# Layer 0 values as three reduced-precision products, masked keys held for half the heads, and a new written-out order

## Chip, cores and metric

The kernel runs on one NeuronCore of a Trainium2 chip. The metric is the device time of one execution, in microseconds. Lower is better.

## The reference, cut to what matters

Sixty-four batches of a residual stream x (256 tokens of 256 columns) pass through two layers, each with gated cross attention over a context of 120 tokens and a gated feed-forward part:

```python
x = x + tanh(g_xattn[0]) * attention0(layernorm(x), ctx)   # 16 heads of 64, keys and values from ctx @ Wk.T, ctx @ Wv.T
x = x + tanh(g_ffn[0])   * experts0(layernorm(x))          # softmax gate with a threshold, 8 experts of 256x256, all computed
x = x + tanh(g_xattn[1]) * attention1(layernorm(x), ctx)   # 16 heads of 16
x = x + tanh(g_ffn[1])   * experts1(layernorm(x))          # routed experts over 512 tokens
```

In this kernel the last part is computed for the first 512 tokens (two batches), after all the others. The reference's routing covers those tokens only.

## The kernel before, in words

All tensors have 128 partitions. Work is cut into small steps named by stage: `n_*` (load, layer norm, transposes, keys, values, queries and maxima of layer 0 for the next batch), `x_*` (scores, softmax, output of attention 0), `p_*` (gate of the first experts and the second context load), `y_*` (the experts, named `y_ffn`, and attention 1 of the batch before), `z_*` (its output), `m_*` (the last part, at the end). A turn of the loop runs one step list, `ORDER`, over four batches at once: x on batch i, n on i+1, p on i, y on i-1, z on i-2. Every engine walks through the same list and executes those steps for which its table has a function (`run`, L441), so `ORDER` fixes the order of each engine's queue, and nothing but semaphores holds the engines together. `ENDS` has lists of their own for the first and the last turns. The last argument of each engine's table call names the step at which its loop body begins.

TensorE's matmuls come in two kinds. A product of three parts (`products`, L867) keeps an operand as a high part of the reduced type fp32r and a low part that is the rest, and adds hi x hi, lo x hi and hi x lo. A plain float32 matmul (`products32`, L873) is one call that the trace shows as two instructions. ScalarE writes the high part with a cast (`hi_of`, L710), VectorE writes the low part with a subtraction from PSUM (`lo_of`, L1248), and for the queries of layer 0 and the attention output GpSimd does that subtraction (L639, L644). Before the change the keys and values of layer 0 (`x_k`, `x_v`) are plain float32 products from `ctxT`. `x_v` is two steps, `n_v 0` and `n_v 1`, each of 2 products with 512 columns.

Most results pass through a ring of four PSUM banks (`g`). A step that fills a bank waits for the fill four places ahead of it to be emptied (`Ring.to_fill`). The four `scores` banks are used two at a time: `x_st` g writes a pair and, from g = 2 on, waits until the exponential of g - 2 has been taken by ScalarE (`x_probs.wait(pe, i, g - 1)`).

The softmax needs each row's maximum. GpSimd makes `kmx`, the keys of each head pair masked for one head and the other (`x_k`, L632, 4 pairs for one instruction). TensorE multiplies it with the queries (`n_max`, L936). VectorE reduces (L1296), TensorE transposes (`n_maxt`, L954), and ScalarE copies the result (L787). `n_max` n takes token half n // 2 and head half n % 2.

Other lines that matter: exponential L810, gate softmax chain L1317 to L1338, its transposes `p_wt` L1089 and copies L782 and L1344, attention 1's values product `y_pv` L1039, VectorE's `y_mul` L1267 to L1274, ScalarE's `y_hi` L843, the second context copy `p_ctx` L721, transposes of the maxima L954, experts L867 (ew), store of a batch L511, weight splits L684 and L1200, wo's staged load.

Of the kernel before, what the change touches and what calls it, by code (L numbers as in the profile page):

```python
# [1508 lines left out]
```

## Time and profile before

| | us |
|---|---|
| median of 3 runs | 3699.72 (3698.71 to 3702.0) |
| the profiled execution | 3701.58 |
| its span, first to last instruction | 3699.8 |
| mean granted TensorE clock | 0.995 of full speed |
| TensorE busy, share of the span | 99% |
| VectorE, ScalarE, GpSimd busy | 64%, 45%, 41% |

Starts and durations are of one profiled execution. A matmul's duration overlaps the next one's, since matmuls are pipelined, so what a group of them takes is read from the start of its first to the start of what follows.

### The profile page before, as it was taken

The numbers are of one execution on the slowest core, as the hardware profiler recorded it, in microseconds if no ns is written. First come the engines' busy times: TensorE is split into PE (matmuls) and PEld (weight loads), VectorE is DVE, ScalarE is ACT, GpSimd is POOL, SyncE is SP. The second block draws the span as 40 slices with busy tenths as digits, with TensorE's granted clock in tenths as the row PEclk, the third lists the DMA queues.
The fourth block names the chain that finished last, engine by engine and source line by source line (L and its number), as shares of the span: only waits on it lengthen the run. The fifth ranks groups of instructions, "written<-read, shape, count | busy, mean of one in ns | idle before, by whom it ended". The sixth has DMA issues, their size and how long they took to land.

```text
span 3699.8 us, 96766 instructions
## 1 busy us (share of the span) xinstructions
PE 3653.1 (99%) x34836; PEld 3003.3 (81%) x34836; DVE 2379.0 (64%) x5438; ACT 1675.2 (45%) x3115; POOL 1522.5 (41%) x1718
## 2 busy tenths in 40 slices
PE   7999999999999999999999999999999999999998
PEld 5888888888888888888888888888888888888865
DVE  4666666666666666666666666666666666666675
ACT  4444444444444444444444444444444444444431
POOL 3334434434434434434434434434434434434433
PEclk8999999999999999999999999999999999999999
DMA  3000000000000000000000000000000000000001
GB/s 98 11 14 17 12 12 17 12 12 17 12 12 17 12 12 17 12 12 17 12 12 17 12 12 17 12 14 16 12 15 14 12 15 14 12 16 14 13 32 59
DMA packets 58923, 64.91 MB, mean 18 GB/s; under 512 B 5345, under 2 KB 55809, under 8 KB 58241
## 3 DMA queue, kind: packets, MB, share of 16 engines
q1 hardware_dynamic: 57389, 62.93, 5.4%
q10 hardware_dynamic: 1491, 1.40, 0.1%
q8 instruction: 29, 0.48, 0.1%
q14 instruction: 14, 0.11, 0.0%
HBM read 47.01 MB, written 17.30 MB: 17 GB/s over the span
## 4 chain that ended last, share of the span: by engine, by line
issue 62%; POOL 24%; PE 9%; POOLq 3%; DVE 1%; ACT 0%; SPq 0%; DMA 0%; DVEq 0%; ACTq 0%
POOL q_lo L639 6%; POOL q_lo L644 4%; PE g L873 3%; POOL xn L583 3%; PE g L867 3%; POOL kmx L632 2%; POOLq L581 2%; POOL y_x L615 2%; POOL x_res L595 2%; POOL kbd_hi L623 2%; POOL x_rstd L578 1%; PE scores L867 1%; POOL y_rstd L574 1%; POOLq L188 0%; PE scores L970 0%
## 5 line engine op out<-in xcount | busy, mean ns | idle before, releaser
L810 ACT ACTIVATE prob<-scores 120x1024 f32<-120x1024 f32 x512 | 497.0, 1020 | 160.8 <-PE scores L1008 119.8
L1357 DVE SCALAR_TENSOR_TENSOR x<-g,lg_w,x 128x256 f32<-128x256 f32 x1024 | 483.1, 482 | 59.6 <-PE g L867 31.1
L1296 DVE TENSOR_REDUCE x_nm<-g 128x4 f32<-128x480 f32 x512 | 307.0, 652 | 195.5 <-PE g L936 195.4
L710 ACT CAST q_hi<-g 128x512 fp32r<-128x512 f32 x256 | 149.9, 586 | 593.3 <-PE g L867 593.3
L867 PE MATMUL g<-ew_hi,yT_hi 128*128 128x512 f32 x1024 | 416.0, 406 | 0.0
L644 POOL TENSOR_TENSOR q_lo<-an,q_hi 128x512 fp32r<-128x512 f32 x256 | 328.9, 1295 | 204.9 <-ACT q_hi L839 204.9
L867 PE MATMUL g<-ew_lo,yT_hi 128*128 128x512 f32 x1024 | 401.9, 392 | 0.0
L867 PE MATMUL g<-ew_hi,yT_lo 128*128 128x512 f32 x1024 | 398.9, 390 | 0.0
L1296 DVE TENSOR_REDUCE y_nm<-g 128x4 f32<-128x480 f32 x512 | 301.0, 650 | 143.4 <-PE g L947 143.3
L1261 DVE TENSOR_TENSOR an<-g,inv 128x512 f32<-128x512 f32 x256 | 170.9, 689 | 296.6 <-ACT inv L829 188.6
L639 POOL TENSOR_TENSOR q_lo<-q_full,q_hi 128x512 fp32r<-128x512 f32 x256 | 325.5, 1283 | 10.7 <-ACT q_full L744 10.4
L623 POOL TENSOR_TENSOR kbd_hi<-k_hi,own_row 128x480 fp32r<-128x480 f32 x64 | 63.2, 987 | 646.2 <-DVE k_lo L1282 646.1
L574 POOL TENSOR_TENSOR x_rstd<-x_mv,eps 128x2 f32<-128x2 f32 x64 | 12.5, 195 | 753.2 <-DVE x_mv L1221 753.2
L867 PE MATMUL g<-xT_hi,wq_hi 128*128 128x256 f32 x1024 | 306.1, 299 | 5.5 <-issue 5.5
L867 PE MATMUL scores<-wo_hi,q_hi 128*128 128x256 f32 x1024 | 306.9, 300 | 0.1
L867 PE MATMUL g<-xT_lo,wq_hi 128*128 128x256 f32 x1024 | 289.3, 282 | 0.0
L867 PE MATMUL scores<-wo_hi,q_lo 128*128 128x256 f32 x1024 | 288.2, 281 | 0.0
L867 PE MATMUL g<-xT_hi,wq_lo 128*128 128x256 f32 x1024 | 287.8, 281 | 0.0
L867 PE MATMUL scores<-wo_lo,q_hi 128*128 128x256 f32 x1024 | 287.6, 281 | 0.0
L873 PE MATMUL g<-ctxT,wk_s 128*128 128x120 f32 x2048 | 251.3, 276 | 0.6 <-ACT ctxT L717 0.6
L1020 PE MATMUL g<-prob,vx 120*32 120x256 f32 x4096 | 246.3, 380 | 0.0
L873 PEld LDWEIGHTS g<-ctxT,wk_s 128*128 128x128 f32 x2048 | 242.5, 194 | 1.4 <-issue 1.4
(215 smaller groups left out, 9447.7 us busy)
## 6 DMA issues: line engine op xcount, KB each, us to landing
out<-y_x SPq DMA_DIRECT2D x64, 256.0 KB, 2.2
x_in<-in_x SPq DMA_DIRECT2D x61, 256.0 KB, 2.7
ctx_in<-in_ctx SPq DMA_DIRECT2D x123, 120.0 KB, 2.0
wk_s<-in_gu SPq DMA_DIRECT2D x8, 512.0 KB, 3.8
vx<-in_ew SPq DMA_DIRECT2D x2, 1024.0 KB, 5.1
wk_s<-in_wk SPq DMA_DIRECT2D x1, 1024.0 KB, 5.1
prob<-in_wq SPq DMA_DIRECT2D x1, 1024.0 KB, 7.9
wv_s<-in_wv SPq DMA_DIRECT2D x1, 1024.0 KB, 10.3
```

The lines of the kernel that those rows point to most:

```text
L583: ins = g.tensor_scalar(xn[:, t, :], x1[:, t, :], y_minus[:, t:t + 1], y_rstd[:, 1, t:t + 1], ALU.add, ALU.mult)
L623: last = g.tensor_tensor(kbd1[part][:], k1[part][:].bitcast(F32).unsqueeze(2).broadcast_to([P, KD, HR1, NK]), own_row[:].unsqueeze(1).unsq ...
L639: g.tensor_tensor(flat(q[1][:, 2 * c:2 * c + 2, :]), q_full[:, c % 2, :], flat(q[0][:, 2 * c:2 * c + 2, :]).bitcast(F32), ALU.subtract).th ...
L644: g.tensor_tensor(q[1][:, 2 * h:2 * h + 2, :], an[:, 2 * (h % 2):2 * (h % 2) + 2, :], q[0][:, 2 * h:2 * h + 2, :].bitcast(F32), ALU.subtra ...
L710: a.copy(dst, ring.bank(job)[:, 0:cols]).then_inc(done.sem, 1)
L810: a.activation(prob[:, e].rearrange("p o u s -> p (o u s)"), scores[0:NK, banks, :].rearrange("p o c -> p (o c)"), ACT.Exp, scale=scale).t ...
L867: ins = t_.matmul(out_, lhsT[u], rhs[v], start=first and n == 1, stop=last and n == 3 * len(terms))
L873: ins = t_.matmul(out_, lhsT, rhs, start=n == 0, stop=n == len(terms) - 1)
L1020: ins = t_.matmul(ring.bank(X_PV[g])[32 * j:32 * j + 32, a * S:(a + 1) * S], vx[0:NK, col:col + 32], prob[:, g, j % 2, j // 2, :], start=T ...
L1261: ring.has_emptied(v.tensor_tensor(an[:, 2 * (g % 2):2 * (g % 2) + 2, :], ring.bank(X_PV[g])[:].rearrange("p (a s) -> p a s", a=2), inv[:, ...
L1296: ring.has_emptied(v.tensor_reduce(heads, ring.bank(job[1])[:, 0:4 * NK].rearrange("p (h n) -> p h n", h=4), AX_X, ALU.max, negate=True), ...
L1357: ins = v.scalar_tensor_tensor(out=x1[:, t, :], in0=ring.bank(Y_FFN[j])[:, o * D:(o + 1) * D], scalar=lg_w[:, t, 2 * n + o:2 * n + o + 1], ...
```

## The change

1. `wv` is split into a high and a low part when the weights are loaded, and `x_v` multiplies three parts. The context of layer 0 gets a high part (a second ScalarE copy) and a low part (a new VectorE step). The keys' product stays float32 and waits for the first copy alone.
2. `kmx` holds 4 head pairs instead of 8 and is made twice for a batch. The first is made at `n_k 0`, the second at `n_max 1`, when TensorE has read the first. `n_max` now runs over the head halves outside and the token halves inside.
3. The gate weights are read in place. The last part's buffers move, and its gate weights come in halves.
4. `wv` is staged as the weights are. The experts' weights are staged in four pieces instead of two, and there is a third staging buffer.
5. `ORDER` and `ENDS` are new, as are the steps at which each engine's loop body begins.

```diff
 ORDER = (
-    ("n_load", 0), ("x_st", 0), ("x_st", 1), ("n_stat", 0), ("y_ffn", 0), ("y_ffn", 1), ("z_hi", 1), ("y_ffn", 2),
-    ("n_norm", 0), ("y_ffn", 3), ("y_ffn", 4), ("y_ffn", 5), ("n_tr", 0), ("y_ffn", 6), ("y_ffn", 7), ("y_k", 0),
-    ("x_st", 2), ("y_stat3", 0), ("x_st", 3), ("x_pv", 0), ("x_mul", 0), ("x_sum", 0), ("x_hi", 0), ("x_mul", 1),
-    ("x_mul", 2), ("x_sum", 1), ("x_pv", 1), ("x_pv", 2), ("x_pv", 3), ("y_tr3", 0), ("x_hi", 1), ("z_out", 0),
-    ("x_mul", 3), ("x_hi", 2), ("y_q", 0), ("x_hi", 3), ("y_v", 0), ("y_res", 0), ("n_ctx", 0), ("x_out", 0),
-    ("y_max", 0), ("x_out", 1), ("x_out", 2), ("y_max", 1), ("x_out", 3), ("p_stat", 0), ("n_q", 0), ("p_load", 0),
-    ("n_k", 0), ("y_maxt", 0), ("n_q", 1), ("n_k", 1), ("p_tr2", 0), ("n_q", 2), ("y_maxt", 1), ("n_q", 3),
-    ("p_gate", 0), ("n_max", 0), ("y_st", 0), ("n_max", 1), ("p_lg", 0), ("n_v", 0), ("n_maxt", 0), ("n_max", 2),
-    ("y_st", 1), ("n_max", 3), ("n_v", 1), ("n_maxt", 1), ("p_wt", 0), ("y_mul", 0), ("y_pv", 0), ("y_pv", 1),
-    ("p_eb", 0), ("y_mul", 1), ("n_res", 0), ("p_ctx", 0), ("y_hi", 0),
+    ("x_st", 0), ("x_st", 1), ("n_load", 0), ("x_st", 2), ("x_st", 3), ("y_ffn", 0), ("y_k", 0), ("y_ffn", 1),
+    ("n_stat", 0), ("y_ffn", 2), ("z_hi", 1), ("y_ffn", 3), ("y_v", 0), ("n_norm", 0), ("y_ffn", 4), ("y_ffn", 5),
+    ("n_tr", 0), ("y_ffn", 6), ("y_ffn", 7), ("x_sum", 0), ("x_pv", 0), ("x_pv", 1), ("y_stat3", 0), ("x_mul", 0),
+    ("x_hi", 0), ("x_mul", 1), ("x_sum", 1), ("x_hi", 1), ("x_pv", 2), ("x_mul", 2), ("x_pv", 3), ("y_tr3", 0),
+    ("x_hi", 2), ("x_mul", 3), ("n_ctx", 0), ("x_hi", 3), ("z_out", 0), ("y_q", 0), ("n_k", 0), ("x_out", 0),
+    ("y_max", 0), ("y_res", 0), ("x_out", 1), ("x_out", 2), ("y_max", 1), ("x_out", 3), ("p_stat", 0), ("n_q", 0),
+    ("n_q", 1), ("y_maxt", 0), ("y_maxt", 1), ("n_k", 1), ("n_q", 2), ("p_load", 0), ("n_max", 0), ("p_tr2", 0),
+    ("y_st", 0), ("n_max", 1), ("n_q", 3), ("p_gate", 0), ("y_st", 1), ("n_res", 0), ("n_max", 2), ("p_lg", 0),
+    ("n_v", 0), ("n_maxt", 0), ("n_v", 1), ("n_max", 3), ("p_wt", 0), ("y_mul", 0), ("y_pv", 0), ("y_pv", 1),
+    ("n_maxt", 1), ("y_hi", 0), ("y_mul", 1), ("p_ctx", 0), ("p_eb", 0),
 )
...
-        w1_s = pair("w1", [P, 2 * KD * D + KD * NE])
-        wk_s, wv_s = sb("wk_s", [P, KD, INNER]), sb("wv_s", [P, KD, INNER])
+        GATES = KD * NE
+        w1_s = pair("w1", [P, GATES + 2 * KD * D])
+        wv_s = pair("wv", [P, KD, INNER])
+        wk_s = sb("wk_s", [P, KD, INNER])
...
+        def gate_s(n, k):
+            return w1_s[n][:, k * NE:k * NE + P]
...
-        kmx = sb("kmx", [P, NPAIR, 2, NK], F32R)
+        kmx = sb("kmx", [P, NPAIR // 2, 2, NK], F32R)
...
+        ctxT, ctxT_s = sb("ctxT", [P, KD, NK]), pair("ctxT", [P, KD, NK])
...
-        inter = [a.rearrange("p (k n) -> p k n", k=KD) for a in (vx1[:, KD * NTOK:2 * KD * NTOK], wv_f[:, TT * D:2 * TT * D])]
-        gu_s = [wk_f[:, r * 4 * D:(r + 1) * 4 * D].rearrange("p (k g n) -> p k g n", k=KD, g=2) for r in range(2)]
+        inter = [[flat(inv[:]), vx1[:, NTOK:KD * NTOK]], [wk_f[:, (2 + k) * NTOK:(3 + k) * NTOK] for k in range(KD)]]
+        gu_s = [q_full[:, r, :].rearrange("p (k g n) -> p k g n", k=KD, g=2) for r in range(2)]
...
-        STAGES = (0, 1, 0, 1, 1)
-        STAGED = (1, len(wo_blocks), 2, len(wo_blocks) + 1, len(wo_blocks) + 2)
-        STAGE_FREE = (0, 0, 1, 2, 4)
+        STAGES = (0, 1, 0, 1, 2, 2, 2, 2)
+        STAGED = (1, 1, 1 + len(wo_blocks), 3, 1, 2, 3, 4)
+        STAGE_FREE = (0, 0, 1, 2, 0, 5, 6, 7)
...
+            load_split(2)
+            load_split(4)
+            load_split(3)
             sp.dma_start(w1k_s[:], w1k).then_inc(last_in, 16)
             sp.dma_start(w1v_s[:], w1v).then_inc(last_in, 16)
+            for n in range(5, NSPLIT):
+                load_split(n)
...
+            def m_gate_next(i, n):
+                if n + 2 < KD * NE:
+                    ring.m_full(sp, *M_GU[n])
+                    m_gate_weights(i, n + 2)
...
+                if c:
+                    ring.full(pool, i, X_MAX[3])
+                g.tensor_tensor(kmx[:],
                                 kT[0][:, 4 * c:4 * c + 4, :].bitcast(F32).unsqueeze(2).broadcast_to([P, 4, 2, NK]),
                                 half[:].unsqueeze(1).unsqueeze(3).broadcast_to([P, 4, 2, NK]),
                                 ALU.mult).then_inc(x_kmx.sem, 1)
+
+            def x_k_first(i, c):
+                if c == 0:
+                    x_k(i, 0)
+
+            def x_k_second(i, n):
+                if n == 1:
+                    x_k(i, 1)
...
-            run(pool, ("x_mul", 3), {"n_stat": n_norm, "n_res": n_res, "p_stat": y_norm2, "y_stat3": y_stat3, "y_res": y_res, "y_k": y_k,
+            run(pool, ("x_pv", 3), {"n_stat": n_norm, "n_res": n_res, "p_stat": y_norm2, "y_stat3": y_stat3, "y_res": y_res, "y_k": y_k,
...
-                ring.has_emptied(a.copy(flat(ctxT[:]), ring.bank(X_CTX)[:, 0:KD * NK]), X_CTX)
+                a.copy(flat(ctxT[:]), ring.bank(X_CTX)[:, 0:KD * NK]).then_inc(x_ctx_in.sem, 1)
+                a.copy(flat(ctxT_s[0][:]), ring.bank(X_CTX)[:, 0:KD * NK]).then_inc(x_ctx_in.sem, 1)
...
-            run(act, ("y_st", 1), {"n_load": n_load, "p_load": p_load, "n_tr": x_tr, "n_ctx": x_ctx, "n_k": x_k, "n_v": x_v,
+            run(act, ("n_q", 3), {"n_load": n_load, "p_load": p_load, "n_tr": x_tr, "n_ctx": x_ctx, "n_k": x_k, "n_v": x_v,
...
-                ring.to_fill(pe, i, X_K[c], X_CTX)
+                ring.to_fill(pe, i, X_K[c])
+                x_ctx_in.wait(pe, i, 1)
...
-                    pe.wait_ge(wv_in, 16)
+                    pe.wait_ge(split_lo, WV)
                 ring.to_fill(pe, i, X_V[c], X_CTX)
-                ins = products32(ring.bank(X_V[c])[0:NK, :],
-                                 [(ctxT[:, k, :], wv_s[:, k, 512 * c:512 * (c + 1)]) for k in range(KD)])
+                ins = products(ring.bank(X_V[c])[0:NK, :],
+                               [(both(ctxT_s, ALL, k, ALL), both(wv_s, ALL, k, slice(512 * c, 512 * (c + 1))))
+                                for k in range(KD)])
...
             def x_max(i, n):
-                t, c = n // 2, n % 2
+                c, t = n // 2, n % 2
                 x_kmx.wait(pe, i, c + 1)
                 ring.to_fill(pe, i, X_MAX[2 * n:2 * n + 2], *X_Q[2 * c:2 * c + 2])
                 for job, pairs in zip(X_MAX[2 * n:2 * n + 2], ((0, 1), (2, 3))):
                     for u in pairs:
                         ins = t_.matmul(ring.bank(job)[:, u % 2 * 2 * NK:(u % 2 + 1) * 2 * NK],
-                                        q[0][:, 4 * c + u, t * P:(t + 1) * P], flat(kmx[:, 4 * c + u]), start=True, stop=True)
+                                        q[0][:, 4 * c + u, t * P:(t + 1) * P], flat(kmx[:, u]), start=True, stop=True)
                     ring.has_filled(ins, job)
...
             def x_maxt_in_(i, t):
-                ring.to_fill(pe, i, X_MAXT[t], *X_MAX[4 * t:4 * t + 4])
+                ring.to_fill(pe, i, X_MAXT[t], *X_MAX[2 * t:2 * t + 2], *X_MAX[4 + 2 * t:6 + 2 * t])
...
-            run(pe, ("y_res", 0), {
+            run(pe, ("x_sum", 0), {
...
+            def x_ctx(i, _):
+                x_ctx_in.wait(dve, i, 2)
+                ring.has_emptied(v.tensor_tensor(flat(ctxT_s[1][:]), ring.bank(X_CTX)[:, 0:KD * NK],
+                                                 flat(ctxT_s[0][:]).bitcast(F32), ALU.subtract), X_CTX)
...
-            run(dve, ("y_ffn", 7), {"n_stat": n_stat, "n_norm": n_norm, "p_stat": p_stat, "y_stat3": y_stat3,
+            run(dve, ("x_hi", 0), {"n_stat": n_stat, "n_norm": n_norm, "p_stat": p_stat, "y_stat3": y_stat3,
```

## Rows read from the trace of the kernel before

**Rows 1.** The page: its span and the busy time of each engine.
```profile
span 3699.8 us, 96766 instructions
PE 3653.1 (99%) x34836; PEld 3003.3 (81%) x34836; DVE 2379.0 (64%) x5438; ACT 1675.2 (45%) x3115; POOL 1522.5 (41%) x1718
```

**Rows 2.** Timeline of SP's queue, two stores; columns: start us, us, engine, line, operation.
```profile
169.65 0.39 SPq L511 DMA_DIRECT2D out<-y_x  x1
...
3492.86 0.39 SPq L511 DMA_DIRECT2D out<-y_x  x1
```

**Rows 3.** Windows, one turn: busy us (and count) of PE, PEld, DVE, ACT, POOL.
```profile
1500.68:1556.07 55.39, 55.39 (x542) 45.93 (x540) 36.02 (x83) 25.71 (x49) 23.01 (x26) 1.00 0.04 14
```

**Rows 4.** Timeline of PE: the two float32 value steps and what follows each.
```profile
1520.92 1.88 PE L873 MATMUL g<-wv_s,ctxT 128*120 128x512 f32 x4
1522.63 0.27 PE L954 MATMUL g<-ident,x_nm 128*128 128x128 f32 x1
...
1524.97 1.88 PE L873 MATMUL g<-wv_s,ctxT 128*120 128x512 f32 x4
1526.69 0.27 PE L954 MATMUL g<-ident,x_nm 128*128 128x128 f32 x1
```

**Rows 5.** Timeline of PE: the first expert products after the scores.
```profile
1531.70 0.50 PE L867 MATMUL g<-ew_hi,yT_hi 128*128 128x512 f32 x1
1532.04 0.40 PE L867 MATMUL g<-ew_hi,yT_lo 128*128 128x512 f32 x1
1532.27 0.39 PE L867 MATMUL g<-ew_lo,yT_hi 128*128 128x512 f32 x1
```

**Rows 6.** Timeline of PE: p_wt, y_pv, and the first score step.
```profile
1526.80 0.38 PE L1089 MATMUL g<-ident,lg_w 128*128 128x128 f32 x2
1527.11 1.93 PE L1039 MATMUL g<-prob,vx 120*32 120x256 f32 x32
...
1529.62 0.38 PE L970 MATMUL scores<-q_hi,kT_hi 64*120 64x256 f32 x2
```

**Rows 7.** Timeline of ACT in the same stretch.
```profile
1527.53 0.73 ACT L782 CAST wT<-g 8x256 fp32r<-8x256 f32 x2
1529.72 0.36 ACT L721 COPY ctxT<-g 128x240 f32<-128x240 f32 x1 [1.47 <-PE g L897]
1530.71 0.51 ACT L843 ACTIVATE q_hi<-an,bqkv_s 128x256 fp32r<-128x256 f32 x1 [0.63 <-DVE an L1274]
1531.13 1.00 ACT L810 ACTIVATE prob<-scores 120x1024 f32<-120x1024 f32 x1
```

**Rows 8.** Timeline of DVE in the same stretch.
```profile
1528.29 0.41 DVE L1344 TENSOR_TENSOR wT<-g,wT 8x256 fp32r<-8x256 f32 x1 [1.82 <-ACT wT L782]
1528.73 0.72 DVE L1267 STREAM_TRANSPOSE turned<-g 128x512 f32<-128x512 f32 x1
...
1530.23 0.45 DVE L1274 STREAM_TRANSPOSE an<-y_an 128x256 f32<-128x256 f32 x1
```

**Rows 9.** Timeline of DVE: first and last instruction of the gate's softmax.
```profile
1521.81 0.17 DVE L1317 TENSOR_REDUCE lg_n<-g 128x2 f32<-128x16 f32 x1
...
1523.97 0.24 DVE L1338 SCALAR_TENSOR_TENSOR lg_w<-lg_w,tg,lg_n 128x16 f32<-128x16 f32 x1
```

**Rows 10.** Timeline of POOL: masked keys, then two low parts of the queries.
```profile
1517.10 1.78 POOL L632 TENSOR_TENSOR kmx<-kT_hi,half 128x960 fp32r<-128x960 f32 x1
1518.84 2.52 POOL L639 TENSOR_TENSOR q_lo<-q_full,q_hi 128x512 fp32r<-128x512 f32 x2
```

**Rows 11.** Timeline of PE: n_q 3, n_max 0 (y_st 0 follows), n_max 1.
```profile
1516.25 0.36 PE L867 MATMUL g<-xT_hi,wq_hi 128*128 128x256 f32 x1
...
1518.47 0.61 PE L936 MATMUL g<-kmx,q_hi 128*128 128x240 f32 x4
...
1520.15 0.72 PE L936 MATMUL g<-kmx,q_hi 128*128 128x240 f32 x4
```

**Rows 12.** Timeline of ACT in the prologue: the high part of wo.
```profile
21.02 1.90 ACT L684 CAST wo_hi<-vx 128x2048 fp32r<-128x2048 f32 x1 [2.54 <-DMA vx<-in_wo]
```

More of the change, by code:

```diff
@@ L84 @@
-        ("x_out", 2), ("y_max", 1), ("x_out", 3), ("p_stat", 0), ("n_q", 0), ("n_k", 0), ("y_maxt", 0), ("n_q", 1),
-        ("n_k", 1), ("p_tr2", 0), ("n_q", 2), ("y_maxt", 1), ("n_q", 3), ("p_gate", 0), ("n_max", 0), ("y_st", 0),
-        ("n_max", 1), ("p_lg", 0), ("n_v", 0), ("p_load", 0), ("n_max", 2), ("n_maxt", 0), ("y_st", 1), ("n_max", 3),
-        ("n_v", 1), ("p_wt", 0), ("n_maxt", 1), ("y_mul", 0), ("y_pv", 0), ("n_res", 0), ("y_pv", 1), ("p_ctx", 0),
-        ("p_eb", 0), ("y_hi", 0), ("y_mul", 1),
+        ("n_load", 0), ("y_ffn", 0), ("y_ffn", 1), ("n_stat", 0), ("x_st", 0), ("x_st", 1), ("y_ffn", 2), ("y_ffn", 3),
@@ new lines @@
+        ("n_norm", 0), ("y_k", 0), ("y_ffn", 4), ("n_tr", 0), ("y_ffn", 5), ("x_st", 2), ("x_st", 3), ("y_ffn", 6),
+        ("y_ffn", 7), ("x_sum", 0), ("y_stat3", 0), ("x_pv", 0), ("x_pv", 1), ("x_mul", 0), ("x_hi", 0), ("x_mul", 1),
+        ("x_sum", 1), ("y_v", 0), ("y_tr3", 0), ("x_mul", 2), ("x_pv", 2), ("x_hi", 1), ("x_hi", 2), ("y_res", 0),
+        ("x_pv", 3), ("x_mul", 3), ("n_ctx", 0), ("y_q", 0), ("x_hi", 3), ("n_k", 0), ("x_out", 0), ("y_max", 0),
+        ("n_res", 0), ("x_out", 1), ("x_out", 2), ("y_max", 1), ("x_out", 3), ("p_stat", 0), ("n_q", 0), ("n_q", 1),
@@ L89 @@
+        ("y_maxt", 0), ("y_maxt", 1), ("n_k", 1), ("n_q", 2), ("n_max", 0), ("p_tr2", 0), ("p_load", 0), ("y_st", 0),
+        ("n_max", 1), ("n_q", 3), ("p_gate", 0), ("y_st", 1), ("n_max", 2), ("p_lg", 0), ("n_v", 0), ("n_maxt", 0),
+        ("n_v", 1), ("n_max", 3), ("p_wt", 0), ("y_pv", 0), ("y_pv", 1), ("n_maxt", 1), ("y_mul", 0), ("p_eb", 0),
+        ("p_ctx", 0), ("y_mul", 1), ("y_hi", 0),
     ),
     B - 1: (
-        ("x_st", 0), ("x_st", 1), ("m_coef", 0), ("y_ffn", 0), ("y_ffn", 1), ("y_ffn", 2), ("y_ffn", 3), ("y_ffn", 4),
@@ L97 @@
[L97 to L106 removed]
+        ("x_st", 0), ("x_st", 1), ("y_ffn", 0), ("m_coef", 0), ("y_ffn", 1), ("y_ffn", 2), ("y_ffn", 3), ("m_coef", 1),
@@ new lines @@
+        ("p_stat", 0), ("m_ct", 0), ("p_load", 0), ("y_maxt", 0), ("m_tr", 1), ("y_maxt", 1), ("m_dnb", 0),
+        ("m_bias", 0), ("y_st", 0), ("y_v", 0), ("p_tr2", 0), ("m_gu", 0), ("y_mul", 0), ("p_gate", 0), ("y_pv", 0),
+        ("p_lg", 0), ("p_ctx", 0), ("y_hi", 0), ("y_st", 1), ("m_gu", 1), ("p_wt", 0), ("y_pv", 1), ("p_eb", 0),
+        ("y_mul", 1),
+    ),
+    B: (
+        ("m_sig", 0), ("y_ffn", 0), ("y_k", 0), ("y_ffn", 1), ("y_ffn", 2), ("z_hi", 1), ("y_ffn", 3), ("m_sig", 1),
+        ("y_v", 0), ("y_ffn", 4), ("y_ffn", 5), ("y_ffn", 6), ("y_ffn", 7), ("m_gu", 2), ("y_stat3", 0), ("m_sig", 2),
+        ("y_tr3", 0), ("z_out", 0), ("m_dnw", 1), ("m_gu", 3), ("m_dnw", 0), ("y_q", 0), ("y_max", 0), ("m_dn", 0),
+        ("m_sig", 3), ("y_res", 0), ("m_weights", 2), ("m_dn", 1), ("y_max", 1), ("y_maxt", 0), ("y_maxt", 1),
@@ L513, in m_load @@
             def m_load(i, _):
-                for job in (X_K[1], X_V[1]):
-                    ring.full(sp, B - 1, job)
+                ring.full(sp, B - 1, X_K[1])
+                x_qlo.wait(sp, B - 1, 4)
                 sp.wait_ge(y_stored.sem, 16 * (B - 3))
@@ L647, in m_zero @@
             def m_zero(i, _):
+                ring.full(pool, B - 1, X_MAXT[1])
                 g.memset(m_cT, 0.0).then_inc(m_zeroed, 1)
```

210 lines of the change are left out of this document (94 added, 116 removed).

## The prediction

> **What bounds the kernel now.** I read the page first. TensorE (PE) is busy 99% of the span, and the other engines 64% or less [rows 1]. An average can hide stages with other limits, so I looked next at the stores. The first and the last one inside the regular part are 3323.21 us apart [rows 2]. The kernel stores 64 batches, three of them after that, so these are 60 turns of 55.39 us, which is nine tenths of the span. In one turn PE is busy for all 55.39 us, VectorE (DVE) for 36.0, ScalarE (ACT) for 25.7, GpSimd (POOL) for 23.0, at full clock [rows 3]. The turn is therefore worth what PE's own queue takes, from start to start. Work on another engine costs something only where PE has to wait for it.
>
> **The values.** A value step took 1.71 and 1.72 us (1520.92 to 1522.63, 1524.97 to 1526.69) [rows 4]. These are four instructions of 512 columns in plain float32. The new step has six instructions of 512 columns of the kind that the experts use, and those follow each other at 0.23 us (1532.04 to 1532.27) [rows 5], so it takes 6 x 0.23 = 1.38 us. Two steps save 3.43 - 2.76 = 0.67 us for each batch. The spacing is read to 0.01 us, so the bounds are 0.61 and 0.73 (spacings of 0.235 and 0.225).
>
> Beside the row stands a rule of the Trainium skill, "TensorE: Matmul & The Clock Gate", section "Back-to-back issue gap": a matmul of 512 columns takes 518 cycles at 2.4 GHz, an estimate of 0.216 us. By it a batch would save 0.84 us, 11 us more over the kernel. The row on this very kind of product decides, with 0.23.
>
> **Changes of kind on PE.** The first of a run of expert products took 0.34 us against 0.23 for the others [rows 5]; after a transpose, another tiling of the array or plain float32 there is some 0.1 us on top. I counted runs of one kind in the order lists (full products, float32, transposes, row-tiled scores, column-tiled values): 37 a turn before, 33 after. The four score steps become one run, two queries' steps come together, `n_ctx` goes beside `y_tr3`; against that `y_k` and `y_v` now cut the experts' run. Four fewer at 0 to 0.11 give 0 to 0.44 us. I take 0.2, since not every kind of change shows the 0.1.
>
> **Scores in one run: a new wait.** `x_st 2` needs the exponential of `x_st 0`. Before, the experts stood between them. Now four score steps follow each other, and ACT must have taken the first exponential when two are done. Set P = start of `p_wt` (1526.80 before). PE gets to `x_st 2` at P + 0.31 (`p_wt`) + 2.51 (`y_pv`, `p_eb`, `p_ctx`, 1527.11 to 1529.62) [rows 6] + 0.11 (`n_maxt 1`, 1526.69 to 1526.80) [rows 4, 6] + 1.97 (two score steps, 1529.62 to 1531.70 less one change of kind) [rows 5, 6] = P + 4.90. ACT's queue has `y_hi 0` and the `p_ctx` copy ahead of the exponentials. The transposes end at P + 0.38 [rows 6], so the `wT` copies start at P + 0.42. From there 0.76 to DVE's `wT` (1527.53 to 1528.29) [rows 7, 8], 0.44 to the start of `y_mul 0`, 1.95 to its end (1528.73 to 1530.68) [rows 8], 0.03 to `y_hi 0`, 0.42 until the next ACT instruction (1530.71 to 1531.13), about 0.3 for the copy of 0.36, then 1.00 for the exponential [rows 7] and 0.04 for the signal. That is P + 5.36. PE waits 0.46 us a turn. The bounds are 0 (the copy or `y_hi` slips out of the way and `y_mul` starts earlier) and 0.9 (the chain is later by one more copy and PE must refill after the wait). `x_st 3` follows without a wait: it wants P + 6.3, as the second exponential ends.
>
> **Other work, each with its cover.** The second context copy on ACT (0.36 us by the copy of that size [rows 7]) and the new subtraction on DVE (about 0.4, as the 0.41 of L1344 [rows 8]) lie in queues with 29 and 19 us of room a turn [rows 3]. The keys wait for the first copy only, and the values come more than 10 us later. The masked keys are the same two instructions of 1.78 us [rows 10]; behind the wait for `n_max 1` on POOL stand the last queries' low part and `n_res`, whose readers come 2 us later or more. The gate's softmax gets tight. It began 0.89 us after the value step (1520.92 to 1521.81), behind the two reductions, and took 2.40 [rows 4, 9], so it ends 3.29 us after that step's start. `p_wt` came 5.88 after it and comes now after 2 x 1.38 + 0.24 for two changes of kind and a transpose + 0.55 for `n_max 3` (1522.63 to 1524.97 holds two such and a `y_st` of 1.13) = 3.55. Room 0.26 us. For this and like places (`y_q` on the last low part, the score banks) I put 0.06 us a turn, with 0 and 0.3 as ends. SP's loads of x and of the context move with their steps; they were issued tens of us ahead of use and stay more than 5 ahead. The loop's edge moves on four engines; where it was, PE showed no gap, and I put nothing, up to 0.3.
>
> **A turn:** -0.67 - 0.20 + 0.46 + 0.06 = -0.35 us (55.04), x 60 = -21.0 us.
>
> **The ends.** The other four batches' values save 4 x 0.67 = 2.7 us. In the prologue ACT waited for wo's eight transfers until 21.02 (2.54 us shown idle, with a value copy ready behind) [rows 12]; now wv, one transfer, stands at that place, but wo comes later, behind wq's split, and the experts' weights in four pieces through one buffer. Between +5 and -5 us, I take -1. In the tail the last store no longer stands behind the last output product: 12 products of 0.12 and the following update, -1. The last part's weights come in halves two uses ahead, at no cost.
>
> **Sum.** Against the profiled execution of 3701.58 us: -21.0 - 2.7 - 1 - 1 = -25.7, or 3675.9. The median shown is 1.9 lower than that execution, so the forecast for a median is **3674.0 us**.
>
> **The rivals.**
> - *A, the wait for the exponential is hidden.* For it: ACT has 29 us of room a turn. Against: the list puts `y_hi 0` and `p_ctx` ahead of it in ACT's queue. The turn loses 0.81 us, x 60 = 48.6, with the ends 53.3, which gives 3646 us.
> - *B, the wait is 0.9 us,* through a late copy, a refill, or more small waits beside it, since a tight queue has many. The turn is then 0.09 us longer, which takes the ends' 4.7 us back: 3700 us, no difference.
> - *C, slower: the second masked keys come late at `n_max 2`.* POOL starts them when `n_max 1` is filled. Until `n_max 2` PE has `n_q 3` and `p_gate` (2.22, 1516.25 to 1518.47) and `y_st 1` (1.68 less 0.55 for an `n_max`, 1518.47 to 1520.15) [rows 11], 3.35 us together. The keys need 1.78 and a signal, so 1.3 us remain. One low part of 1.26 [rows 10] in front just fits; POOL 1.9 us behind makes each turn wait 0.6, 36 us in all, giving 3710. It decides from a wait of 0.43 a turn, which takes back the 25.7 us. Against: POOL is idle for 32 us of the turn, and the layer norm ahead of the queries is no later than before.
>
> **How the numbers follow.** Forecast 0.48, A 0.26, B 0.12, C 0.14. A measurement of this kernel can tell about 0.2%, 7.4 us, from no change. The forecast, A and a sixth of B are faster: 0.76. The rest of B is within: 0.10. C is slower: 0.14. The range reaches down to A with somewhat more from the changes of kind (0.07 us a turn, 4 us) and up to no change: 3642 to 3701.
>
> **What would show it.** Store to store 55.04 us. A value step of 1.4 us with six instructions. PE idle for about 0.5 us before `x_st 2`, released by ACT's exponential, and nowhere more than 0.1 otherwise. POOL's second masked keys done more than 1 us before `n_max 2`. The forecast is wrong if the turn is under 54.7 or over 55.3, if that wait is missing, or if a wait stands at `n_max 2` or at `p_wt`.

## The result, and the profile after

The changed kernel takes 3687.91 us (median of 8 runs, 3684.48 to 3690.54) against 3699.48 for the kernel before on the same chip (8 runs, 3695.84 to 3702.0). The ratio is 0.997, with a 95% interval of 0.9962 to 0.9979: faster by 11.6 us, 0.3%. The forecast was 3674.0 us, 13.9 lower.

The profiled execution took 3687.96 us. Its page (span and busy time of each engine) and two stores of SP's queue, those that answer to [rows 1, 2]:

```profile
span 3686.2 us, 97544 instructions
PE 3611.0 (98%) x35092; PEld 3047.9 (83%) x35092; DVE 2439.7 (66%) x5503; ACT 1724.6 (47%) x3180; POOL 1532.4 (42%) x1718
```
```profile
169.02 0.39 SPq L523 DMA_DIRECT2D out<-y_x  x1
...
3481.25 0.39 SPq L523 DMA_DIRECT2D out<-y_x  x1
```

The 60 turns take 3312.23 us, 55.20 each against 55.39 [rows 2], so 11.0 us of the 13.6 between the two spans lie there. The first store comes 0.6 us earlier, and what follows the last of these stores is 2.0 us shorter. The window of one turn, as [rows 3]:

```profile
1493.98:1549.18 55.20, 54.74 (x547) 46.67 (x546) 36.99 (x84) 26.50 (x50) 23.22 (x27) 1.00 0.04 14
```

PE is now idle for 0.46 us in a turn where it had been idle for none. The page's rows of waits of PE, counted over the whole execution (us in total, times, longest), say where:

```profile
PE scores L991 <- ACT prob L828: 16.2, 62, 0.3
...
PE scores L991 <- issue: 11.7, 59, 0.2
```

Both are in the score steps, once in almost every turn. PE's timeline shows the two places, with the value steps ahead of them as [rows 4] had them (start us, us, engine, line, operation, tiles, count, idle before it and its releaser):

```profile
1515.33 0.47 PE L886 MATMUL g<-wv_hi,ctxT_hi 128*120 128x512 f32 x1
1515.64 0.40 PE L886 MATMUL g<-wv_hi,ctxT_lo 128*120 128x512 f32 x1
1515.88 0.40 PE L886 MATMUL g<-wv_lo,ctxT_hi 128*120 128x512 f32 x1
...
1516.82 0.27 PE L975 MATMUL g<-ident,ctx_nm 128*128 128x128 f32 x1
1516.84 0.47 PE L886 MATMUL g<-wv_hi,ctxT_hi 128*120 128x512 f32 x1
...
1518.82 0.43 PE L1110 MATMUL g<-ident,lg_w 128*128 128x128 f32 x2
1519.24 1.93 PE L1060 MATMUL g<-prob,vx 120*32 120x256 f32 x32
1521.10 0.33 PE L975 MATMUL g<-ident,ctx_nm 128*128 128x128 f32 x1
1521.27 0.37 PE L916 MATMUL g<-ident,ctx_nm 120*128 120x120 f32 x2
1521.40 0.48 PE L1118 MATMUL g<-eb,wT 128*128 128x256 f32 x2
1522.08 0.38 PE L991 MATMUL scores<-q_hi,kT_hi 64*120 64x256 f32 x2 [0.20 <-issue]
...
1523.93 0.30 PE L995 MATMUL scores<-x_nmT,ident_r 64*120 64x256 f32 x2
1524.48 0.38 PE L991 MATMUL scores<-q_hi,kT_hi 64*120 64x256 f32 x2 [0.26 <-ACT prob L828]
```

Two waits are to be seen. `p_eb` (L1118) takes 0.68 us to `x_st 0`. Before, it took 0.34, but to another step (the context's transposes, 1528.98 to 1529.32 in the trace of before). To `x_st 0` itself, without a wait, it takes 0.41, as an experiment below shows. So `x_st 0` waits 0.27, and 0.07 is a change of kind. The last product of `x_st 1` stands at 1523.93; such products follow each other at 0.12, and the next step starts 0.55 later, so `x_st 2` waits 0.43. The sum, 0.70 us, is more than the idle time shown (0.46), because the modelled tail of the last matmul counts as busy. Start to start is the reading that adds up. The Trainium skill, "Perfetto Trace Analysis", section "Identifying the Most-Contended Engine", says that TensorE's matmul busy share is not a good measure of how close it is to its limit; this trace agrees, since two waits take 1.3% of the turn and the idle time shown is 0.8%.

What the ACT queue did meanwhile:

```profile
1518.51 0.59 ACT L752 COPY vx<-g 120x512 f32<-120x512 f32 x1 [0.74 <-PE g L886]
...
1521.47 0.27 ACT L800 CAST x_nmT<-g 128x128 fp32r<-128x128 f32 x1 [1.44 <-PE g L975]
1522.48 0.51 ACT L861 ACTIVATE q_hi<-an,bqkv_s 128x256 fp32r<-128x256 f32 x1 [0.74 <-DVE an L1298]
1522.89 0.34 ACT L734 COPY ctxT<-g 128x240 f32<-128x240 f32 x1
1523.31 1.97 ACT L828 ACTIVATE prob<-scores 120x1024 f32<-120x1024 f32 x2
```

The copy L800 takes the result of `n_maxt 1` (L975, 1521.10) and is done at 1521.74. `x_st` asks for it (`ring.all_empty(pe, i, X_MAXT)`), and `n_maxt 1` now stands only 0.98 us ahead of `x_st 0`, where 2.93 lay between them before (1526.69 to 1529.62) [rows 4, 6].

The first line shows a third, smaller wait. `y_pv 0` now fills the bank of the ring that held the second half of the values, and the copy L752 empties it at 1519.10; `y_pv 0` starts at 1519.24, 0.14 later. With the float32 values of the first experiment the copy ends at 1538.06 and `y_pv 0` starts at 1538.20, again 0.14 later. `p_wt` takes 0.42 us to `y_pv 0` here (1518.82 to 1519.24), 0.48 there and 0.31 before [rows 6], so this wait is about 0.11 a turn, and 0.17 there.

The second masked keys were in time: POOL finished them at 1513.33, PE used them at 1514.63.

```profile
1511.54 1.79 POOL L646 TENSOR_TENSOR kmx<-kT_hi,half 128x960 fp32r<-128x960 f32 x1 [0.27 <-PE g L957]
```
```profile
1514.63 0.72 PE L957 MATMUL g<-kmx,q_hi 128*128 128x240 f32 x4
```

### The profile page after: what moved, and what is told of

Read it like the earlier page. It is cut to its first block, busy times and chain, and to the rows that moved or that the text cites. A ratio compares the mean times of both kernels' runs of the same rounds, so it can differ in the third digit from the quotient of the medians.

```text
span 3686.2 us, 97544 instructions
## 1 busy us (share of the span) xinstructions
PE 3611.0 (98%) x35092; PEld 3047.9 (83%) x35092; DVE 2439.7 (66%) x5503; ACT 1724.6 (47%) x3180; POOL 1532.4 (42%) x1718
## 4 chain that ended last, share of the span: by engine, by line
PE 95%; ACT 2%; DVE 1%; issue 1%; DMA 0%; POOL 0%; DVEq 0%; POOLq 0%; ACTq 0%
PE g L886 38%; PE scores L886 13%; PE g L892 12%; PE g L1041 6%; PE scores L991 5%; PE g L957 4%; PE g L1060 3%; PE scores L1025 3%; PE scores L1051 3%; PE g L906 3%; ACT prob L828 2%; PE g L968 1%; PE scores L995 1%; PE scores L1029 1%; PE g L916 1%
## 5 line engine op out<-in xcount | busy, mean ns | idle before, releaser
L1381 DVE SCALAR_TENSOR_TENSOR x<-g,lg_w,x 128x256 f32<-128x256 f32 x1024 | 494.8, 483 | 231.6 <-PE g L886 198.7
L1320 DVE TENSOR_REDUCE ctx_nm<-g 128x4 f32<-128x480 f32 x512 | 313.1, 654 | 205.3 <-PE g L957 202.2
L886 PE MATMUL g<-ew_hi,yT_hi 128*128 128x512 f32 x1024 | 431.8, 422 | 0.0
L586 POOL TENSOR_TENSOR y_rstd<-y_mv,eps 128x2 f32<-128x2 f32 x128 | 25.2, 197 | 924.7 <-DVE y_mv L1240 918.0
L886 PE MATMUL g<-xT_hi,wq_hi 128*128 128x256 f32 x1024 | 292.7, 286 | 0.0
L646 POOL TENSOR_TENSOR kmx<-kT_hi,half 128x960 fp32r<-128x960 f32 x128 | 229.0, 1789 | 118.6 <-ACT kT_hi L722 102.1
```

The lines of the kernel that those rows point to most:

```text
L646: g.tensor_tensor(kmx[:], kT[0][:, 4 * c:4 * c + 4, :].bitcast(F32).unsqueeze(2).broadcast_to([P, 4, 2, NK]), half[:].unsqueeze(1).unsquee ...
L886: ins = t_.matmul(out_, lhsT[u], rhs[v], start=first and n == 1, stop=last and n == 3 * len(terms))
L1320: ring.has_emptied(v.tensor_reduce(heads, ring.bank(job[1])[:, 0:4 * NK].rearrange("p (h n) -> p h n", h=4), AX_X, ALU.max, negate=True), ...
L1381: ins = v.scalar_tensor_tensor(out=x1[:, t, :], in0=ring.bank(Y_FFN[j])[:, o * D:(o + 1) * D], scalar=lg_w[:, t, 2 * n + o:2 * n + o + 1], ...
```

## The experiments

Each starts from the changed kernel unless said otherwise and was compared with the kernel before on its chip. Where a turn is given it is (store 60 turns later less first store) / 60, as above; for the changed kernel that is 55.20.

### The values alone, in the new order and in the old

The first has float32 values again, in the new order. It leaves out the products with the low parts of wv and of the context.

```diff
-                ins = products(ring.bank(X_V[c])[0:NK, :],
-                               [(both(ctxT_s, ALL, k, ALL), both(wv_s, ALL, k, slice(512 * c, 512 * (c + 1))))
-                                for k in range(KD)])
+                ins = products32(ring.bank(X_V[c])[0:NK, :],
+                                 [(ctxT[:, k, :], wv_s[0][:, k, 512 * c:512 * (c + 1)].bitcast(F32)) for k in range(KD)])
```

> The changed kernel with the layer 0 values back as plain float32 products (its high part of wv alone is used, so the values lack wv's low part; everything else, the second context copy and the new order too, stays). Theory: TensorE's own queue is the bound, a value step took 1.49 and 1.47 us and will take 1.71 to 1.73 again, so the turn goes from 55.20 to 55.65 us, 27 us for the kernel. Rival: the steps after them have slack made by a wait (the gate's softmax or the first exponential end late), so that the longer value steps only eat that wait: the turn stays under 55.4.

Measured: 3730.38 us, ratio 1.0082 (1.0066 to 1.0099), turn 55.85. The new values are worth 0.65 us a turn here, more than I expected. Without them the new order with all else is 0.46 us a turn slower than the kernel before (55.85 against 55.39). Of that 0.70 are the two waits, which this trace has in the same size, so everything else the order does, the wait at `y_pv 0` included, gives back 0.24 on balance.

The second takes the kernel before, in its old order, and gives `x_v` six products of the reduced kind. It reads parts of wq in place of wv and the context, so the values are not computed, and it has no second context copy and no new subtraction.

```diff
+                    pe.wait_ge(split_lo, WQ)
...
-                ins = products32(ring.bank(X_V[c])[0:NK, :],
-                                 [(ctxT[:, k, :], wv_s[:, k, 512 * c:512 * (c + 1)]) for k in range(KD)])
+                ins = products(ring.bank(X_V[c])[0:NK, :],
+                               [((wq_s[0][:, k, 0:NK], wq_s[1][:, k, 0:NK]),
+                                 (wq_s[0][:, k, 512 * c:512 * (c + 1)], wq_s[1][:, k, 512 * c:512 * (c + 1)]))
+                                for k in range(KD)])
```

> The kernel before with its value steps as six fp32r products of the same shapes (they read wq's two parts instead of the context and wv, so the values are not computed; no second context copy is made). It prices the values alone in the old order. Theory: about -0.45 us a turn (55.39 to 54.9), 27 to 30 us for the kernel, since a value step pays 0.1 us more for its first product than the plain count of 6 x 0.23. If my recorded count holds it is -0.67 (54.7). Rival: the old order has waits that the longer values covered (p_wt behind the gate's softmax), and the gain is under 0.3.

Measured: 3697.79 us, ratio 0.9995 (0.9985 to 1.0004), turn 55.35. The same saving on PE is worth 0.04 us a turn in the old order. DVE's timeline and PE's, in that stretch:

```profile
1518.86 1.22 DVE L1299 TENSOR_REDUCE x_nm<-g 128x4 f32<-128x480 f32 x2 [0.55 <-PE g L939]
...
1522.16 0.24 DVE L1341 SCALAR_TENSOR_TENSOR lg_w<-lg_w,tg,lg_n 128x16 f32<-128x16 f32 x1
1522.31 2.35 DVE L1299 TENSOR_REDUCE x_nm<-g 128x4 f32<-128x480 f32 x4
```
```profile
1523.02 0.49 PE L867 MATMUL g<-wq_hi 128*120 128x512 f32 x1
...
1524.71 0.33 PE L957 MATMUL g<-ident,x_nm 128*128 128x128 f32 x1
```

From 1518.86 to 1524.66 DVE has two reductions, the gate's softmax and four more reductions with one gap of 0.37 us, in which ACT takes the gate's exponential, and `n_maxt 1` starts 0.05 us after the last of them. The second value step lasts 1.69 us to what follows it, as long as in float32 (1.72) [rows 4], since PE now waits at its end for DVE. So the reordering wasn't an extra: without it DVE would have kept the gain.

### Is the wait at x_st 2 the chain through y_hi and the copy?

The forecast had the exponential late because `y_hi 0` and the `p_ctx` copy stand ahead of it in ACT's queue. This order has the copy ahead of `y_hi 0`:

```diff
-    ("n_maxt", 1), ("y_hi", 0), ("y_mul", 1), ("p_ctx", 0), ("p_eb", 0),
+    ("n_maxt", 1), ("p_ctx", 0), ("y_hi", 0), ("y_mul", 1), ("p_eb", 0),
```

> The changed kernel with the step p_ctx ahead of y_hi 0 in the loop's list. Only ScalarE's queue changes: the context copy is taken while ScalarE waits for y_mul 0, so the first exponential starts 0.42 us earlier. Theory (the wait at x_st 2 is the end of the chain y_mul 0, y_hi 0, copy, exponential): the wait of 0.43 us falls to under 0.1 and the turn to 54.8, 25 us for the kernel. Rival (x_st 3 or a later step takes the wait over, as exponentials come 0.97 us apart and score steps 0.94): the turn stays over 55.1.

Measured: 3689.52 us, 0.9972 (0.996 to 0.9985), turn 55.22. No gain.

```profile
1523.60 0.36 ACT L734 COPY ctxT<-g 128x240 f32<-128x240 f32 x1
1524.40 0.51 ACT L861 ACTIVATE q_hi<-an,bqkv_s 128x256 fp32r<-128x256 f32 x1 [0.45 <-DVE an L1298]
1525.24 1.97 ACT L828 ACTIVATE prob<-scores 120x1024 f32<-120x1024 f32 x2 [0.32 <-PE scores L995]
```

ACT is now idle for 0.32 us ahead of the exponential and waits for the scores, and the exponential still begins 1.24 us after `x_st 0` (1524.00). In the changed kernel it was 1.23, where the copy happened to end at that moment. So the floor of this wait is set by PE's own scores: 1.24 until ACT can begin, then about 1.17 for the exponential and its signal, 2.41 in all, against two score steps of 0.98. My chain was no cause; to pull it in changes nothing.

### The wait at x_st 0: n_maxt 1 earlier

```diff
-    ("n_v", 0), ("n_maxt", 0), ("n_v", 1), ("n_max", 3), ("p_wt", 0), ("y_mul", 0), ("y_pv", 0), ("y_pv", 1),
-    ("n_maxt", 1), ("y_hi", 0), ("y_mul", 1), ("p_ctx", 0), ("p_eb", 0),
+    ("n_v", 0), ("n_maxt", 0), ("n_v", 1), ("n_max", 3), ("p_wt", 0), ("y_mul", 0), ("y_pv", 0), ("n_maxt", 1), ("y_pv", 1),
+    ("y_hi", 0), ("y_mul", 1), ("p_ctx", 0), ("p_eb", 0),
```

> The changed kernel with n_maxt 1 between y_pv 0 and y_pv 1. It takes the wait of about 0.3 us ahead of x_st 0 away. Theory (x_st 2 starts when the exponential chain ends, whatever stands before it): the wait before x_st 0 goes, the one before x_st 2 grows by as much, and the turn stays within 0.05 us of 55.20. Rival (each wait is lost by itself): the turn falls to 54.9.

Measured: 3688.5 us, 0.9972 (0.996 to 0.9983), turn 55.24. From `y_pv 0` to `x_st 0` it is 2.85 us, against 2.84 in the changed kernel (1519.24 to 1522.08):

```profile
1522.54 1.07 PE L1060 MATMUL g<-prob,vx 120*32 120x256 f32 x16
1523.54 0.33 PE L975 MATMUL g<-ident,ctx_nm 128*128 128x128 f32 x1
1523.80 1.07 PE L1060 MATMUL g<-prob,vx 120*32 120x256 f32 x16
1524.80 0.42 PE L916 MATMUL g<-ident,ctx_nm 120*128 120x120 f32 x2
1524.98 0.48 PE L1118 MATMUL g<-eb,wT 128*128 128x256 f32 x2
1525.39 0.38 PE L991 MATMUL scores<-q_hi,kT_hi 64*120 64x256 f32 x2
```

The wait is gone: from `p_eb` to `x_st 0` it is 0.41, the copy of the maxima being long done. But cutting the column-tiled `y_pv` in two costs as much: 1.00 + 0.26 + 1.00 where 1.86 + 0.17 had been. The time met the expectation, by another way: the wait at `x_st 2` did not grow (2.41 from `x_st 0`, as before the edit).

### The order of the waits in x_st

`x_st` asks for the transposed maxima first (the late one at `x_st 0`), then for the queries' low part and an exponential, both long fulfilled there. Six kernels change only this. In the first, the maxima come last:

```diff
-                ring.all_empty(pe, i, X_MAXT)
                 x_qlo.wait(pe, i, g + 1)
                 if g >= 2:
                     x_probs.wait(pe, i, g - 1)
                 else:
                     y_probs.wait(pe, i - 1, 0)
+                ring.all_empty(pe, i, X_MAXT)
```

> The changed kernel with the waits of x_st in another order: the one on the banks of the maxima, which comes last in time, now stands last in TensorE's queue, behind those on the queries' low part and the exponentials. ScalarE's copy ended at 1521.74 and the first weights load of x_st 0 came at 1522.05. Theory (the 0.3 us between are the other waits, which TensorE's queue takes one by one after the late one): x_st 0 starts 0.15 to 0.2 us earlier and the turn falls from 55.20 to 55.0, 10 us for the kernel. Rival (0.3 us is what a wait costs until weights are loaded, whatever their number): no change, 55.2.

Measured: 3674.4 us, 0.9938 (0.9921 to 0.9954), turn 54.97, 0.23 less, for the same waits in another order. Against the kernel before on the same chip that is 23.2 us less, where it was 11.6 for the changed kernel. The copy of the maxima on ACT and `x_st 0` on PE:

```profile
1517.38 0.27 ACT L800 CAST x_nmT<-g 128x128 fp32r<-128x128 f32 x1 [1.45 <-PE g L975]
```
```profile
1517.79 0.38 PE L991 MATMUL scores<-q_hi,kT_hi 64*120 64x256 f32 x2
```

From the copy's end (1517.65) to `x_st 0` it is now 0.14 us, against 0.34 in the changed kernel. The next asks for the maxima at `x_st 0` only, last in line:

```diff
+                if g == 0:
+                    ring.all_empty(pe, i, X_MAXT)
```

> The changed kernel, with the waits of a score step in the order that gave 3674.4 us (queries' low part, exponential, transposed maxima last), and the wait for the transposed maxima asked only by the first of the four score steps. If each wait in TensorE's queue costs time of its own even when it has long been fulfilled, three fewer a turn take off another 0.05 to 0.2 us a turn: 3662 to 3671 us. Rival, only waits queued behind a late one cost anything: no difference from 3674 us, within 3 us.

Measured: 3674.4 us, 0.9932 (0.9916 to 0.9949), turn 55.03. No further gain, as the rival had it. Then two fulfilled waits more, behind the late one (after the waits of the changed kernel):

```diff
+                if g == 0:
+                    x_qlo.wait(pe, i, 1)
+                    y_probs.wait(pe, i - 1, 0)
```

> The changed kernel, with two more waits in x_st 0 behind the late one for the transposed maxima, both repeats of waits that are fulfilled. If a fulfilled wait behind a late one costs 0.06 to 0.1 us (two of them moved ahead of it took off 0.2 us at this place), the turn is 0.12 to 0.2 us longer: 3695 to 3700 us, and the distance from the gate transposes p_eb to x_st 0 goes from 0.68 to about 0.85. Rival, the gain of the reordering was something else: 3688 us, 0.68 as before.

Measured: 3694.37 us, 0.9989 (0.9979 to 0.9998), turn 55.32, 0.12 more. One repeat in place of two (`x_qlo` alone):

> The changed kernel, with one repeat instead of two behind the late wait at x_st 0. If every wait costs alike: half of the 0.12 us a turn that two cost, turn 55.26, 3691 us. If waits go in pairs as one instruction (two repeats added one instruction to each turn in the count of the trace): either all of the 0.12 or none.

Measured: 3685.74 us, 0.9969 (0.9957 to 0.9982), turn 55.20: none of the 0.12. The reordering at `x_st 0` alone:

```diff
+                if g:
+                    ring.all_empty(pe, i, X_MAXT)
                 x_qlo.wait(pe, i, g + 1)
...
+                if g == 0:
+                    ring.all_empty(pe, i, X_MAXT)
```

> The changed kernel, with the waits reordered at x_st 0 alone (transposed maxima last); x_st 1 to 3 keep their order. If the whole gain of the reordering (3674.4 us, turn 54.97) lies in the waits behind the late one at x_st 0, this gives 0.20 us a turn: turn 55.00, 3676 us, within 3. If part of it came from the other three steps, the turn stays above 55.05 and the time above 3680 us.

Measured: 3673.1 us, 0.9934 (0.9917 to 0.995), turn 55.01. The whole gain lies at `x_st 0`. And the two repeats at `x_st 2`, behind its late exponential:

```diff
+                if g == 2:
+                    x_qlo.wait(pe, i, 1)
+                    y_probs.wait(pe, i - 1, 0)
```

> The changed kernel, with two repeats of fulfilled waits at x_st 2, behind its late wait for the exponential. If a fulfilled wait behind a late one costs time wherever it stands, as at x_st 0 (0.12 us a turn for these same two): turn 55.32, 3694 to 3696 us. Rival, the cost is particular to x_st 0 (moving two waits behind the late one at x_st 2 cost nothing there, 2.37 against 2.40 and 2.43 us from x_st 0 to x_st 2): turn 55.20, 3688 us.

Measured: 3688.19 us, 0.9972 (0.9961 to 0.9984), turn 55.20. No cost there. All together, by start to start:

| kernel | instructions | waits behind the late one at `x_st 0` | copy's end to `x_st 0` | `x_st 0` to `x_st 2` |
|---|---|---|---|---|
| maxima last | 97544 | 0 | 0.14 | 2.37 |
| maxima last and once | 97352 | 0 | 0.14 | 2.43 |
| maxima last at `x_st 0` alone | 97544 | 0 | 0.14 | 2.44 |
| changed kernel | 97544 | 2 | 0.34 | 2.40 |
| one repeat | 97545 | 3 | 0.34 | 2.40 |
| two repeats | 97607 | 4 | 0.45 | 2.41 |
| two repeats at `x_st 2` | 97607 | 2 | 0.35 | 2.35 |

Two repeats add 63 instructions, about one a batch, one repeat adds a single one in the whole program, and six waits fewer a turn (two each at three steps) take 192 away, three a batch. So these waits go two to an instruction, and the price goes with the instruction. The Trainium skill, "Perfetto Trace Analysis", section "Identifying Dependency Chains", says that an instruction that waits on several engines may have separate semaphore instructions put ahead of it; the counts agree. The reading that fits at `x_st 0`: what stands behind the late wait is taken only when that is fulfilled, 0.20 us for the first such pair and 0.11 for the next, and what stands ahead of it is over by then and costs nothing. The times and counts are shown, this mechanism is argued: at `x_st 2` the same arrangement costs nothing, or gives 0.05, and why stays open.

### The wait at x_st 2: another step between

```diff
-    ("x_st", 0), ("x_st", 1), ("n_load", 0), ("x_st", 2), ("x_st", 3), ("y_ffn", 0), ("y_k", 0), ("y_ffn", 1),
+    ("x_st", 0), ("x_st", 1), ("n_load", 0), ("y_k", 0), ("x_st", 2), ("x_st", 3), ("y_ffn", 0), ("y_ffn", 1),
```

> The changed kernel with y_k moved from behind y_ffn 0 to between x_st 1 and x_st 2 in the loop's list. The context-copy run showed that the wait at x_st 2 (0.44 us) does not come from y_hi 0 or the copy: the exponential starts 1.24 us after x_st 0, when its scores are there, and takes 1.0 us, and two score steps take only 1.97 us. Theory: with 0.8 to 1.0 us of other work between them that wait is gone and nothing takes its place, and the turn falls to 54.9, 15 to 20 us for the kernel. Rival (y_k itself waits for the context copy or for its bank, or the two more changes of tiling eat the gain): the turn stays over 55.1.

Measured: 3682.35 us, 0.9958 (0.9941 to 0.9975), turn 55.03, 0.18 less. With the waits reordered as well (the maxima last in all four steps):

> Both edits, y_k between the score steps and the waits of x_st reordered. Theory: the two gains add, as the two waits are at different places of TensorE's queue, 54.75 us a turn. Rival (the loop is as tight elsewhere, and a wait of the same size comes up behind): no better than the better one of the two.

Measured: 3669.76 us, 0.9926 (0.9909 to 0.9942), turn 54.84, the best of all: 27.9 us less than the kernel before on the same chip, where it was 11.6 for the changed kernel.

```profile
1518.93 0.32 PE L991 MATMUL scores<-q_hi,kT_hi 64*120 64x256 f32 x2
1519.54 1.15 PE L892 MATMUL g<-ctxT,w1k_s 128*128 128x120 f32 x8
1520.62 0.39 PE L991 MATMUL scores<-q_hi,kT_hi 64*120 64x256 f32 x2
```

`y_k` takes 1.08 us here and took 0.81 between experts (1528.05 to 1528.86 in the changed kernel), so the wait of 0.43 is bought off for 0.27, which leaves 0.16 of the 0.18. The two gains nearly add: 0.23 and 0.18 alone, 0.36 together. With the maxima asked for once:

> The best version so far (3669.8 us: y_k between x_st 1 and x_st 2, waits reordered), with the wait for the transposed maxima asked only by the first score step. If waits that are fulfilled cost time of their own: 3658 to 3667 us. If only waits behind a late one do: 3670 us, within 3.

Measured: 3670.33 us, 0.9922 (0.9906 to 0.9939), turn 54.85. Fulfilled waits with nothing late ahead of them cost nothing, a second time.

### Two parts that should cost nothing

The loop bodies begin at the old steps:

```diff
-            run(pe, ("x_sum", 0), {
+            run(pe, ("y_res", 0), {
```

with `x_mul 3` on POOL, `y_st 1` on ACT and `y_ffn 7` on DVE.

> The changed kernel with the loop bodies of TensorE, VectorE, ScalarE and GpSimd beginning at the steps where they began before. Theory: the edges cost nothing in either place and the turn stays at 55.20 within 0.05 us. Rival (an edge behind y_ffn 7, in front of x_sum 0, costs TensorE time that its old place hid, or the other way round): the turn differs by 0.1 us or more.

Measured: 3688.77 us, 0.9975 (0.9965 to 0.9984), turn 55.21. Nothing. Last, the masked keys whole and made once, with float32 values and without the low part of wv, whose memory they take:

```diff
-        kmx = sb("kmx", [P, NPAIR // 2, 2, NK], F32R)
+        kmx = sb("kmx", [P, NPAIR, 2, NK], F32R)
...
-                       "n_k": x_k_first, "n_max": x_k_second, "n_q": x_q,
+                       "n_k": x_k, "n_q": x_q,
```

> The changed kernel with float32 values (3730.4 us, turn 55.86, when run alone) and in addition the masked keys whole again, all 8 pairs made at n_k 0 and n_k 1, as before the change. Theory, the second making has 1.3 us of room and costs nothing: 3730 us within 3, turn 55.86 within 0.05. Rival, its port or queue time costs other engines something: a turn of 55.7 or less, 3720 or less.

Measured: 3730.14 us, 1.0087 (1.0071 to 1.0104), turn 55.85, equal to its partner with halves. Making them in two halves costs nothing. Half of `kmx` takes 4 x 2 x 120 x 4 = 3840 bytes a partition less; that wv's low part needs them is the reason for the halves, which no run here tests.

## Why the prediction was right or wrong

The direction was right, the size was not: 11.6 us where 25.7 were forecast. Of the 13.9 us between, 10.0 lie in the turns (21.0 forecast, 11.0 measured), 2.1 in the ends, and 1.8 in how the two profiled executions stand to their medians. By term of a turn:

| term | predicted | measured |
|---|---|---|
| values | -0.67 | -0.65 |
| changes of kind (measured: all else of the order) | -0.20 | -0.34 |
| wait at `x_st 2` | +0.46 | +0.43 |
| small waits (measured: 0.27 at `x_st 0`, 0.11 at `y_pv 0`) | +0.06 | +0.38 |
| turn | -0.35 | -0.18 |

- **The step that failed** is "for this and like places I put 0.06 us a turn, with 0 and 0.3 as ends". I priced three places and not the nearest: `n_maxt 1` had moved from ahead of `p_wt` to two short steps before `x_st 0`, and each score step asks for its copy. The sum of rows could have shown it: after the start of `n_maxt 1` some 0.37 us to the copy's start, 0.27 for the copy and its signal (0.14 here), 0.78 in all, against 0.17 + 0.13 + 0.41 = 0.71 for the steps up to `x_st 0`. That gives 0.07 of the 0.27. The other 0.20, the waits queued behind the late one, no row of before showed. Nor did I price `y_pv 0`, which by the new order of fills waits for the copy of the second values, 0.11. Together 0.38 stood where I had put 0.06, which is more than the whole miss of a turn (0.17); the rest of the order gave 0.14 more than its term.
- **The values** came out at their size in part by luck. Two steps take 2.96 us, not 2.76, and so save 0.47 themselves, not 0.67: the first product of each takes 0.31 before the next, by the change of kind, and the others 0.24. The neighbours give it back. From `p_lg` to `y_pv` it is 4.69 us with float32 in the same order (1533.51 to 1538.20) and 4.05 in the changed kernel (1515.19 to 1519.24), 0.64 less: 0.41 in the two value steps and `n_max 3`, and 0.23 in the transposes beside them, `p_lg`, `n_maxt 0` and `p_wt` (0.06 of it is the wait at `y_pv 0`, 0.11 for 0.17). And the term holds only in the new order; in the old it is 0.04, since DVE binds there. The prediction read room of 0.26 us for the gate's softmax and 0.13 was there (its last instruction ended at 1518.69, `p_wt` began at 1518.82); `n_max 3`, put at 0.55 where the rows named for it give 0.59 (1.21 for two, with a transpose of 0.03), took 0.51. The prediction never asked what a shorter value step does to the reductions around it without the reorder.
- **The wait at `x_st 2`** was there, released by ACT's exponential, 0.43 for 0.46. The mechanism was wrong: not the chain through `wT`, `y_mul` and the copy, but the latency of the scores plus the exponential. That the two came out alike is chance. My lower end of 0 for it, and rival A at 0.26, had no room with four score steps in a row: 2.41 us stood against 1.98 even with the copy out of the way.
- **Changes of kind** gave 0.34 as the residue of the rest, so no run shows the term by itself, and reading single steps misleads. `p_ctx` takes 0.13 for 0.30, `y_k` 0.81 for 0.98 and `y_v` 0.68 for 0.86, but what follows them pays: `p_eb` takes 0.41 for 0.34, the first expert product 0.32 behind `y_k` and 0.41 behind `y_v`, where others take 0.23. All expert products of a turn take 11.60 us for 11.20, which gives back more than the 0.35 that `y_k` and `y_v` save.
- **Another part of that residue**, 0.15, is no change of kind but a wait of the old order that is gone. `z_out` with `y_q` takes 2.96 us (1545.94 to 1548.90) for 3.18 (1552.03 to 1555.21 before). Before, `y_q` began 0.27 after the last product of `z_out` where the next follow at 0.12, held by DVE's last low part (ended 1553.63), though PE showed no idle time (lines below). That leaves 0.19 for all else, near the 0.20 forecast, as a residue of gains and losses.
- **Rival C** fell: room of 1.3 us was computed and 1.3 us is what the trace has (1513.33 to 1514.63). Rival B, no difference, was the nearest in size, by "more small waits".
- **The edges** cost nothing, as put. **The ends** gave 2.6 us for 4.7.
- **The row and the rule.** The value products follow each other at 0.236 us (1515.64 to 1516.82, five of them). The Trainium skill, "TensorE: Matmul & The Clock Gate", section "Back-to-back issue gap", gives 518 cycles for 512 columns, at 2.4 GHz an estimate of 0.216 us; this trace differs, and the row's 0.23 was the nearer.
- By its own test (a turn of 54.7 to 55.3, the wait present) the forecast would have stood: that band was too wide for a total where each 0.1 us a turn is 6 us. Its other sign, no wait above 0.1 us but the one at `x_st 2`, did fail at `x_st 0`, as did the value step of 1.4 us (1.49 and 1.47).

The old order's wait at `y_q`, in the timelines of PE and PEld before:

```profile
1553.41 0.28 PE L867 MATMUL scores<-w_lo,q_hi 128*128 128x256 f32 x1
1553.68 0.38 PE L867 MATMUL g<-yT_hi,w_hi 128*128 128x256 f32 x1
```
```profile
1553.68 0.19 PEld L867 LDWEIGHTS g<-yT_hi,w_hi 128*128 128x128 f32 x1 [0.20 <-DVE yT_lo L1248]
```

## What to carry to other kernels

When a written-out order is changed, list for each moved step who waits for it and how far ahead it now stands, and add up that distance in rows of the trace, producer's copy and signal included; the shortest distance is where the gain leaks. A saving on the busiest engine counts only where the next engine isn't a few tenths of a microsecond behind it: try it alone in the old order. Where a step has several waits, try the one that is fulfilled last at the end: here that gave 0.20 us at one step and cost nothing at the others.
